# A two-direction selective scan over rows and columns: partitions as 32 channels by 4 state groups, and du times B by 32x32 matmuls on a diagonal mask

### What does this kernel compute?

```python
x = silu(causal_conv(x, conv_w, conv_b))          # 4 taps
xdbl = jnp.einsum('bld,ed->ble', x, xp_w)         # dt, B, C from x
delta = jax.nn.softplus(jnp.einsum('blr,dr->bld', dt, dt_w) + dt_b)
A = -jnp.exp(A_log)
def step(h, inp):                                 # u is the x above
    u_t, d_t, B_t, C_t = inp
    dA = jnp.exp(d_t[..., None] * A)
    h = dA * h + (d_t * u_t)[..., None] * B_t[:, None, :]
    y = jnp.einsum('bdn,bn->bd', h, C_t)
    return (h, y)
y = (scan of step) + u * D
y = y * silu(z)
return jnp.einsum('bld,cd->blc', y, out_w)
...
x_rec = 0.5 * (xr + xc)                           # rows and columns, each the mean of both directions
out = silu(group_norm(x_rec)) + x                 # then a 3x3 mean filter and a 1x1 convolution, residual
```

### What does the change do?

A partition is now one of 32 channels with one of 4 groups of states, and the 4 states of a group lie one behind the other in the free dimension. A unit is a direction, a pair of sequences and a slice of 32 channels; its scan runs over 2 sequences x 4 states x 128 steps. Delta is copied to the four groups by DMA (32 a tile), and ScalarE reads it from SBUF and writes the decay to SBUF for a whole direction ahead. Du is transposed by TensorE; B comes as a product with u as the weights and is laid on a diagonal mask by VectorE (`make_bm`), and 32 matmuls a unit, of 32 x 32 weights by 128 columns, give du times B in PSUM, where the scan reads it. The three-way split, the ring and `mulb` are gone. GpSimd multiplies in place into one of 8 buffers, and C comes as four products a direction, copied by ScalarE. The input comes in a window per tile; for the columns, the image is transposed through TensorE to a DRAM scratch during the row tiles. The result of each tile is stored to DRAM, and both halves are loaded and added at the end of the image. The delta product of the next tile moves from step 3 to step 0 of a tile. The 64 tiles of an image are one pipeline in place of two of 32.

```diff
+SLICES = 4
+BLOCKS = 4
+STEP = 32
...
-    return unit // 8, (unit // 2) % 4, (2 * (unit % 2), 2 * (unit % 2) + 1)
+    return unit // 8, (unit // 4) % 2, unit % 4
...
+        delta4 = sb("delta4", [P, 2, SLICES, TOK])
+        Cb = sb("Cb", [P, 2, SEQS, SLICES, L])
+        Bm = sb("Bm", [P, 2, BLOCKS, STATES, STEP])
+        duT = sb("duT", [P, 2, BLOCKS, P])
         u = sb("u", [P, 2, 2, TOK])
         delta = sb("delta", [P, 2, TOK])
-        parts = sb("parts", [P, 3, 2, 2 * TOK], BF16)
-        ring = sb("ring", [3 * 32, 4, 2, TOK], BF16)
-        Bb = sb("Bb", [P, 2, TOK])
-        Cb = sb("Cb", [P, 2, TOK])
+        du = sb("du", [P, 2, TOK])
...
-        pd = ctx.enter_context(nc.psum_tensor("pd", [P, 2, 2, 512], F32))
-        pu = ctx.enter_context(nc.psum_tensor("pu", [P, 2, 512], F32))
-        py = ctx.enter_context(nc.psum_tensor("py", [P, 512], F32))
-        pre = ctx.enter_context(nc.psum_tensor("pre", [P, 512], F32))
+        pb = ps("pb", [P, 2, 2, 512])
+        py = ps("py", [P, 512])
+        pre = ps("pre", [P, 512])
+        pc = ps("pc", [P, 512])
+        pt = ps("pt", [P, 512])
+        decay = big[:, 0:DEC].rearrange("p (d h s n t) -> p d h s n t", d=2, h=SLICES, s=SEQS, n=SLICES)
+        hid = big[:, DEC:DEC + 8 * 2 * TOK].rearrange("p (v g) -> p v g", v=8)
+        xrec = big[:, FINAL:FINAL + PIX]
+        first_steps = big[:, 0:DEC].rearrange("p (a t) -> p a t", t=L)[:, :, 0:1]
...
+                start(b, b * PER_IMAGE)
+                body(b, Tile(b, 0, 0, 0))
+                with eng.Fori(0, LOOP) as k:
+                    body(b, Tile(b, 2 * k + 1, 1, k))
+                    body(b, Tile(b, 2 * k + 2, 2, k + 1))
+                for i in range(2 * LOOP + 1, TILES + 1):
+                    body(b, Tile(b, i, i, i // 2))
+                with eng.Fori(0, LOOP) as k:
+                    body(b, Tile(b, 2 * k + TILES + 1, TILES + 1, k + TILES // 2))
+                    body(b, Tile(b, 2 * k + TILES + 2, TILES + 2, k + TILES // 2 + 1))
+                for i in range(TILES + 2 * LOOP + 1, PER_IMAGE):
+                    body(b, Tile(b, i, i, i // 2))
+                flush(b, b * PER_IMAGE + PER_IMAGE)
+                yield b
...
+            def spread_delta(m, d):
+                for h in range(SLICES):
+                    for c in range(SLICES):
+                        sp.dma_start(delta4[32 * c:32 * c + 32, d, h, :],
+                                     delta[32 * h:32 * h + 32, d, :]).then_inc(delta4_loaded[d][h], 16)
...
+            def store_out(b, i, o, m):
+                sp.wait_ge(out_read, m + 1)
+                rows = acc[bass.ds(b, 1), o].rearrange("a c r w -> (a c) r w")[:, bass.ds((i - TILES * o) * SEQS, SEQS), :]
+                sp.dma_start(rows, ostage[:].rearrange("p (s t) -> p s t", s=SEQS)).then_inc(out_stored, 16)
...
-            def spread(n, unit, tensor, bank, q):
-                d, j, _ = unit_parts(unit)
-                if tensor == 1 and q == 0:
-                    pe.wait_ge(ring_loaded[j], n * 96 + 48 * d + 48)
-                return pe.matmul(bank, sel_s[:, q, :], ring[:, j, tensor, :], start=True, stop=True)
-            def spread_du(n, unit, first):
-                if not (first and unit == 0):
-                    pe.wait_ge(mulb_done, n * UNITS + unit)
-                for k, q in enumerate(unit_parts(unit)[2]):
-                    mm = spread(n, unit, 1, pu[:, k, :], q)
-                mm.then_inc(du_ready, 1)
...
+            def turn_du(d):
+                for k in range(BLOCKS):
+                    mm = pe.transpose(pt[:, k * P:(k + 1) * P], du[:, d, k * P:(k + 1) * P], ident[:, :])
+                mm.then_inc(turn_ready, 1)
+            def fill_bt(o, par, d):
+                for k in range(BLOCKS):
+                    mm = pe.matmul(pt[:, k * STATES:(k + 1) * STATES], u[:, par, d, k * P:(k + 1) * P], B_w[:, o, :],
...
+            def product(n, unit, first):
+                d, sp, h = unit_parts(unit)
+                if unit == 0 or unit == 8:
+                    pe.wait_ge(duT_ready, n * 2 + d + 1)
...
+                pe.sem_inc(banks_taken)
+                for k in range(BLOCKS):
+                    for s2 in range(2):
+                        r = 32 * (2 * sp + s2)
+                        to = pb[:, unit % 2, s2, :].rearrange("p (n t) -> p n t", n=SLICES)
+                        for c in range(SLICES):
+                            mm = pe.matmul(to[32 * c:32 * c + 32, :, STEP * k:STEP * k + STEP],
+                                           duT[r:r + 32, d, k, 32 * h:32 * h + 32],
+                                           Bm[r:r + 32, d, k, 4 * c:4 * c + 4, :], start=True, stop=True,
+                                           skip_group_check=True)
+                mm.then_inc(b_ready, 1)
+            def state_sum(n, group):
...
+                pe.wait_ge(mulc_done, n * UNITS + 4 * group + 4)
+                for nh in range(SLICES):
+                    for h in range(SLICES):
+                        v = hid[:, 4 * (group % 2) + h, :].rearrange("p (s n t) -> p s n t", s=2, n=SLICES)[:, :, nh, :]
+                        mm = pe.matmul(py[32 * h:32 * h + 32, 2 * sp * L:2 * sp * L + 2 * L], sum_s[:, :],
+                                       v[:, :, L - 1::-1] if d else v, start=False,
+                                       stop=(group == 3 and nh == SLICES - 1), skip_group_check=True)
                 mm.then_inc(hc_used, 1)
...
+                    product(n, s, t.first)
+                    if s == 0 and t.has1:
+                        pe.wait_ge(u_ready, m + 1)
+                        if t.first:
+                            pe.wait_ge(z_read, n + 1)
...
+            def exps(o, n, d, k):
+                h, nh = k // SLICES, k % SLICES
+                if nh == 0:
+                    act.wait_ge(delta4_loaded[d][h], (n + 1) * 64)
+                step = delta4[:, d, h, :].rearrange("p (s t) -> p s t", s=SEQS)[:, :, 1:L]
+                act.activation(decay[:, d, h, :, nh, 1:L], step, ACT.Exp,
+                               scale=A_s[:, o, h, nh:nh + 1]).then_inc(exp_done, 1)
...
-            def mulb(n, unit, first):
-                d = unit_parts(unit)[0]
-                if unit % 8 == 0:
-                    dve.wait_ge(bc_read, n * 4 + 2 * d + 1)
-                dve.wait_ge(du_ready, n * UNITS + unit + 1)
-                if not (first and unit < 4):
-                    dve.wait_ge(mulc_done, n * UNITS + unit - 3)
-                dve.tensor_tensor(hid[:, unit % 4, :, :], pu[:, :, :],
-                                  Bb[:, d, :].unsqueeze(1).to_broadcast([P, 2, TOK]), ALU.mult).then_inc(mulb_done, 1)
...
+            def scan(n, unit, first):
+                d, sp, h = unit_parts(unit)
+                if unit % 4 == 0 and not (first and unit < 8):
+                    dve.wait_ge(hc_used, n * 4 + unit // 4 - 1)
+                if sp == 0:
+                    dve.wait_ge(exp_done, n * 32 + 16 * d + 4 * h + 4)
+                dve.wait_ge(b_ready, n * UNITS + unit + 1)
+                a = decay[:, d, h, 2 * sp:2 * sp + 2, :, :].rearrange("p s n t -> p (s n t)")
+                dve.tensor_tensor_scan(hid[:, unit % 8, :], a, pb[:, unit % 2].rearrange("p s t -> p (s t)"), 0.0,
...
+            def make_bm(n, d, used):
+                dve.wait_ge(bt_ready, n * 2 + d + 1)
+                dve.wait_ge(b_ready, used)
+                dve.tensor_tensor(Bm[:, d, :, :, :].rearrange("p k n t -> p (k n) t"),
+                                  pt[:, 0:BLOCKS * STATES].unsqueeze(2).to_broadcast([P, BLOCKS * STATES, STEP]),
+                                  sum_s[:, :].unsqueeze(1).to_broadcast([P, BLOCKS * STATES, STEP]),
+                                  ALU.mult).then_inc(bm_ready, 1)
...
+                v = hid[:, unit % 8, :]
+                pool.tensor_tensor(v, v, Cb[:, d, 2 * sp:2 * sp + 2, :, :].rearrange("p s n t -> p (s n t)"),
+                                   ALU.mult).then_inc(mulc_done, 1)
...
+                dve.wait_ge(r_loaded, (b + 1) * 64)
+                for c in range(8):
+                    v = chunk(xrec, c).rearrange("p (r w) -> p r w", w=W)
+                    cols = col_all[:, :, CR * c:CR * c + CR].rearrange("p w r -> p r w")
+                    dve.tensor_tensor(v, v, cols, ALU.add).then_inc(sum_done, 1)
```

More of the change, by code:

```diff
@@ L118, in build @@
         w_pe = sem("dt_product_ready")
[L119 to L126, removed]
+        window_loaded = [sem(f"window_loaded_{k}") for k in range(2)]
+        zeros_ready = sem("zeros_ready")
+        delta4_loaded = [[sem(f"delta4_loaded_{d}_{h}") for h in range(SLICES)] for d in range(2)]
+        xin_loaded = sem("xin_loaded")
+        xt_stored = sem("xt_stored")
+        out_stored = sem("out_stored")
         conv_ready = sem("conv_ready")
@@ L129, in build @@
         dpre_ready = sem("dpre_ready")
-        bc_ready = sem("bc_ready")
+        turn_ready = sem("turn_ready")
+        bt_ready = sem("bt_ready")
```

(185 more changed lines are left out.)

655 lines of the change are left out of this document (267 added, 388 removed).

### What did one profiled run look like?

The page is one execution under the profiler, slowest core; times in us unless marked ns, Lnnn a source line. Parts: engine busy times, 40 slices in busy tenths (PEclk is TensorE's granted clock), DMA queues, the critical chain, the costliest instruction groups (busy, mean ns, idle before and its releaser), DMA issues.

```text
span 36642.6 us, 345247 instructions
## 1 busy us (share of the span) xinstructions
PE 24955.8 (68%) x81172; PEld 6023.6 (16%) x81172; DVE 33929.8 (93%) x22612; ACT 18380.0 (50%) x27347; POOL 25151.9 (69%) x10756
## 2 busy tenths in 40 slices
PE   6667666676666766667666676666766667666676
PEld 1111111111111111111111111111111111111111
DVE  9989999899999999989999899998999989999899
ACT  5545455454554545545455454554545545455454
POOL 6767667676676766767667676676766767667676
PEclk8888888888888888888888888888888888888888
DMA  1111111111111111111111111111111111111111
GB/s 33 23 27 23 27 35 23 26 23 27 34 23 26 23 27 34 23 26 23 27 34 23 26 23 28 33 24 27 23 28 33 24 26 23 28 33 23 26 23 29
DMA packets 1041026, 980.40 MB, mean 27 GB/s; under 512 B 200944, under 2 KB 1021824, under 8 KB 1022176
## 3 DMA queue, kind: packets, MB, share of 16 engines
q1 hardware_dynamic: 1040608, 975.75, 12.8%
HBM read 135.56 MB, written 33.55 MB: 5 GB/s over the span
## 4 chain that ended last, share of the span: by engine, by line
DVE 36%; issue 30%; POOL 17%; PE 15%; DVEq 1%; DMA 1%; ACT 0%; POOLq 0%; SPq 0%; ACTq 0%
DVE hid L730 19%; POOL hc L992 12%; DVE hid L722 10%; PE pre L355 4%; PE py L400 4%; PE pre L356 3%; PE pd L380 2%; POOL tmp L1013 2%; DVE tmp L757 2%; POOL u L998 2%; DVE tmp L753 1%; PE pd L520 1%; DVE zs L748 1%; DMA xp<-in_x_dram 1%; POOL zs L1002 1%
## 5 line engine op out<-in xcount | busy, mean ns | idle before, releaser
L992 POOL TENSOR_TENSOR hc<-hid,Cb 128x1024 f32<-128x1024 f32 x8192 | 20144.5, 2476 | 9499.8 <-PE py L400 9281.8
L730 DVE TENSOR_TENSOR_SCAN hid<-pd,hid 128x1024 f32<-128x1024 f32 x8192 | 18645.7, 2276 | 6.2
L540 ACT ACTIVATE pd<-pd,A_s 128x508 f32<-128x508 f32 x16384 | 10062.0, 653 | 9236.7 <-PE pd L380 9236.6
L380 PE MATMUL pd<-ring,sel_s 96*128 96x512 bf16 x16384 | 5816.8, 442 | 8227.1 <-DVE hid L730 8223.8
L722 DVE TENSOR_TENSOR hid<-pu,Bb 128x1024 f32<-128x1024 f32 x8192 | 9862.6, 1204 | 367.9 <-PE pu L380 363.5
L380 PE MATMUL pu<-ring,sel_s 96*128 96x512 bf16 x16384 | 5616.9, 428 | 2400.5 <-DVE hid L722 2220.8
L400 PE MATMUL py<-hc,sum_s 128*32 128x512 f32 x32768 | 5857.7, 796 | 91.8 <-POOL hc L992 91.4
L380 PEld LDWEIGHTS pd<-ring,sel_s 96*128 96x128 bf16 x16384 | 1126.2, 101 | 12337.2 <-DVE hid L730 11938.1
L380 PEld LDWEIGHTS pu<-ring,sel_s 96*128 96x128 bf16 x16384 | 1339.6, 104 | 9445.6 <-issue 5187.0
L737 DVE TENSOR_SCALAR tmp<-pre,chan_s 128x512 f32<-128x512 f32 x960 | 714.2, 744 | 1507.2 <-PE pre L356 1507.2
L602 ACT ACTIVATE parts<-delta 128x1016 bf16<-128x1016 f32 x512 | 537.8, 1050 | 3104.8 <-DVE delta L761 3104.8
(11 more groups left out here) (117 smaller groups left out, 20569.7 us busy)
## 6 DMA issues: line engine op xcount, KB each, us to landing
ring<-parts SPq DMA_DIRECT2D x12288, 64.0 KB, 2.0
xp<-in_x_dram SPq DMA_DIRECT2D x32, 1536.0 KB, 23.6
xp<-in_x_dram SPq DMA_DIRECT2D x8, 4096.0 KB, 26.5
xp<-in_x_dram SPq DMA_DIRECT2D x16, 2048.0 KB, 20.4
out_dram<-xrec SPq DMA_DIRECT2D x64, 512.0 KB, 5.2
xp<-in_x_dram SPq DMA_DIRECT2D x32, 512.0 KB, 8.6
xrec<-in_convT_dram SPq DMA_DIRECT2D x2, 256.0 KB
xp<-xp SPq DMA_DIRECT2D x16, 32.0 KB, 1.9
```

The lines of the kernel that those rows point to most:

```text
L380: return pe.matmul(bank, sel_s[:, q, :], ring[:, j, tensor, :], start=True, stop=True)
L540: act.activation(v, v, ACT.Exp, scale=A_s[:, o, 4 * j + q:4 * j + q + 1]).then_inc(exp_done, 1)
L730: dve.tensor_tensor_scan(h, pd[:, unit % 2].rearrange("p g t -> p (g t)"), h, 0.0, ALU.mult, ALU.add).then_inc(scan_done, 1)
L992: pool.tensor_tensor(hc[:, unit % 4], hid[:, unit % 4, :, :], Cb[:, d, :].unsqueeze(1).to_broadcast([P, 2, TOK]), ALU.mult).then_inc(mulc_ ...
```

### How fast was the old version?

| | before |
|---|---|
| median of 3 launches | 36666.03 us |
| lowest and highest | 36654.64 and 36668.76 us |
| the profiled launch, its time and its span | 36644.38 us, 36642.6 us |
| mean granted TensorE clock | 0.843 of full speed |
| VectorE busy | 33929.8 us, 93% |
| GpSimd busy | 25151.9 us, 69% |
| TensorE matmuls busy | 24955.8 us, 68% |
| ScalarE busy | 18380.0 us, 50% |
| chain that ended last | VectorE 36%, issue 30%, GpSimd 17%, TensorE 15% |

### Faster or slower?

The edit cost 3.9% of the run time.

The kernel after takes 38071.35 us (median of 4 launches, 38067.95 to 38087.16), the kernel before, on the same chip, 36660.33 us (36647.87 to 36668.76). The ratio is 1.0386, with a 95% interval of 1.0368 to 1.0404: slower by 3.9%. The forecast was 33,100 us, with 30,000 to 38,000 as the range.

What follows compares the result with a forecast made beforehand. The prediction took VectorE to bound the kernel before, busy 64.6 of 67.5 us a tile. Afterwards 512 tiles x 60 us plus 8 image ends x 300 us sum to 33,100 us, range 30,000 to 38,000.

Steps and rivals of the forecast that it cites:

- VectorE's load: Tile loop: VectorE, busy 64.6 us a tile before, keeps about 49 us after multiplies by B, last split step and copy go.
- The small matmuls: TensorE, tile loop: 512 matmuls of 32x32 weights by 128 columns, 128 quartets at 0.265 us, cost 34 us a tile.
- TensorE as a whole: Tile loop: TensorE comes to 65 us a tile, or 48 us if the two row groups also overlap.
- The way to a slower kernel: TensorE, tile loop: each quartet pays its weight load, 0.36 us; TensorE needs 77 us a tile, kernel about 41,800 us.
- something between, partly hidden ... about 60 us a tile: Tile loop: TensorE between 48 and 65 us, partly hidden, plus one new stall of some 5 us, gives about 60 us.
- The stall on u: Step 0 of a tile: the delta product waits for u, made after GpSimd's last multiply; some 5 us a tile.
- The ends of an image: End of each image: about 260 us before, plus about 40 us to reload both partial results; 300 us each, eight times.

### Why was the prediction wrong?

**The outcome.** The kernel became 3.9% slower (38,071 against 36,660 us) although VectorE, the engine that bound it, lost 7,800 us of work (33,930 to 26,122 us busy). The main cause is the order of work in TensorE's queue: waits and lumps of other matmuls stand ahead of the product (32 small matmuls) that each scan needs, and with room for only one product ahead of the scan in progress VectorE idled 21.5 of the 71.2 us of a tile, where it had idled 3.6 of 68.4. Shown by moving two delta products from steps 0 and 1 to steps 2 and 3 of a tile, with the softplus work behind them: the kernel took 35,033 us, 4.5% under the kernel before. With the sums over the states also divided over two steps it took 34,498 us, 5.9% under it, with the same instructions on every engine.

**VectorE's load: met, in part by luck.** The prediction left it about 49 us a tile after the multiplies by B, the last step of the split and the copy had gone and the two on the mask had come. It is 49.7 us. But the terms named (64.6 before, less 19.3, 2.9 and 0.7 for what goes, and 4.8 for what comes) add up to 46.5, not 49. What they lacked is above all the product of delta and u, 3.3 us a tile in place of 1.2: it is two instructions now, and the first takes 2.65 us beside a multiply of GpSimd. The multiply on the mask, priced at 2.4 us from the row of the multiply by B, takes 2.27.

**The small matmuls: overpriced.** A quartet, four matmuls side by side on the four column groups, was priced at 0.265 us, a quarter of a quartet of four times the columns; that made 34 us a tile, or half if the row groups overlap. A unit of eight quartets takes 1.15 us at the high clock, 0.144 a quartet, so they do overlap; with the stretches at the low clock it is 22.0 us a tile (308.75 us of product in 1,000 us, which are 14.05 tiles). TensorE as a whole is busy for 57.5 us a tile, inside the 48 to 65 that was forecast. The way to a slower kernel that was named, small matmuls that don't pipeline and cost 0.36 us a quartet, is not what happened: with 8 matmuls of 512 columns in place of 32 of 128 in each unit, and so a quarter of the instructions, the kernel still took 37,778 us. The 64 records of a unit end 1.15 us after the first began and the last lasts 0.27, so they start (1.15 - 0.27) / 63 = 0.014 us apart in the mean.

The Trainium skill, "TensorE: Matmul & The Clock Gate", section "The mechanism" (Part 3), says that matmuls on different 32x32 tiles of the array run at the same time and start about 4 ns apart. By that the overlap was to be expected, and this case's trace agrees that they overlap; the starts are 14 ns apart in the mean, not 4, with weight loads among them.

**The step that failed: that the loads of the two engines hide one another ("something between, partly hidden ... about 60 us a tile").** From 49 us of VectorE and 48 to 65 us of TensorE the prediction took the tile to be near the larger of the two, with one stall of 5 us added. Even with the measured load of TensorE, 57.5 us, that makes 62.5, and the tile takes 71.2. The two don't hide one another that way. VectorE's work is uneven, with 5.4 us of other operations behind scan 4 and none behind scans 0 to 3; TensorE's is uneven too, and its lumps (the B product, a C product and a sum in step 3, 3.7 us even at the high clock; a C product and a sum in step 10, about 3.0) fall just where VectorE has only a scan of 2.28 us, and in the tile of the trace they took 5.4 and 5.2 us, mostly at the low clock. So TensorE waits for VectorE in one half of a tile (3.9 us at step 8) and VectorE for TensorE in the other, and the tile of 71.2 us is longer than either load. Dividing the sums alone took the kernel to 36,683 us, 1,388 us less. The kernel before didn't have this: a scan had a multiply by B of 1.20 us beside it at every step, and TensorE had time to spare, for it waited for VectorE 498 us in 1,600, 21 us a tile.

**The stall on u: seen, but undersized, and its second effect missed.** Forecast 5 us a tile; VectorE idled 7.0 us ahead of scans 1 and 2. And while TensorE waits for u, 5.9 us, its granted clock falls from 1.00 to 0.50, from the 2.4 to the 1.2 GHz level, for 10.3 us: the next product takes 1.96 us in place of 1.15, and the delta products 2.08 in place of 1.13. With the stretches behind its other waits TensorE is at the low level for 27 of the 72 us of that tile. It also kept ScalarE from its copies of C, for which TensorE waited another 2.0 us at step 3, and so fed the idle time ahead of scan 4. Without it that idle time fell from 5.95 to 3.58 us even though a delta product had come to stand there.

**The ends of an image: overpriced.** The forecast was 300 us each. An image takes 38,071 / 8 = 4,759 us and 64 tiles 64 x 71.08 = 4,549 (the mean of rows and columns over all images), which leaves 210; before it was 4,580 - 64 x 68.39 = 203. The reload is there (VectorE waits 55 us for it in one image end), but there is one start of the pipeline in place of two; what each of them is worth wasn't taken apart. Together the ends hardly changed; the tiles make 64 x 2.69 = 172 of the 179 us that an image grew by. The prediction had 260 us for the ends before, because it took all tiles to last the 67.5 us of a window that holds rows alone.

**Left open.** The two moves take 3,573 us off, from 38,071 to 34,498, and the forecast was 33,100; 12.4 us of idle time a tile are left. How much of it more lookahead would take away wasn't tried: all 8 PSUM banks are in use. Nor was a product with fewer columns, so what TensorE's amount of work costs beside its order isn't known.

### What carries over to other kernels?

When work moves off the engine that binds, lay out the new loads of both engines step by step, not only their sums: an operation that another engine waits for every 2.3 us can have no wait ahead of it in its queue, and no lump longer than the consumer's own work of that step, if only one result is buffered. A product for the next tile belongs at a step where its input has been ready for some time, and long groups of matmuls are best cut over the steps where the consumer has other work. Price a wait on TensorE twice, as the time and as the lower clock in the matmuls behind it: here 5.9 us of waiting, and then 1.96 us in place of 1.15 for a product.

Check too that a window of the trace stands for the whole: here one with tiles of rows alone made a tile 0.8 us too short, and the ends of an image 50 us too long.

### What did the runs show of the hardware?

- **Matmuls of 32x32 on different row and column groups overlap.** In the kernel before, four fp32 matmuls of 512 columns on the four column groups took 1.06 us. Eight of 512 columns, on two row groups as well, took 1.09, and the same columns as 32 matmuls of 128, with four times the weight loads, 1.15.
- **A wait that no engine causes.** About once in two tiles, which is one pass of the loop, TensorE stood still ahead of the first product, for up to 4.2 us:

```profile
10129.63 1.77 PE L444 MATMUL pb<-Bm,duT 32*32 32x128 f32 x64 [4.06 <-issue]
```

  The two pages' rows of the queue that brings instructions, before and after:

```profile
q8 instruction: 150, 2.46, 0.0%
```

```profile
q8 instruction: 5317, 87.11, 1.0%
```

  With a quarter of the small matmuls the queue moved 36.78 MB, and the waits fell from 98.6 to 14.0 us in 4,000 us. The kernel before shows none among the waits of its tiles (9,700 to 11,300 us). In the kernel after, the wait costs little, for the one for u stands behind it and is shorter by it (1.31 us in place of 5.9). The Trainium skill, "Runtime: NRT & Kernel Launch", section "Instruction fetch mechanics", says that a taken branch to instructions that are not in the engine's small buffer forces a fetch before work goes on; the place of the wait agrees, but no run changed the loop alone.
- **VectorE and GpSimd hold each other up on operands in SBUF.** The step `log1p` of VectorE took 1.23 us while GpSimd was idle, and in the kernel with the delta products moved, beside GpSimd's multiplies, 3.27 us, while two of those took 5.67 in place of 4.7 us:

```profile
10059.25 3.27 DVE L825 TENSOR_TENSOR tmp<-tmp 128x1024 f32<-128x1024 f32 x1
```

```profile
10055.76 5.67 POOL L1003 TENSOR_TENSOR big<-big,Cb 128x1024 f32<-128x1024 f32 x2 [2.59 <-DVE big L800]
```

  The times fit turns better than a shared rate. GpSimd's second multiply there ended at 10061.43, and `log1p`, which began at 10059.25, at 10062.52, 1.09 us behind it. The same in the kernel after, where VectorE's product of delta and u comes twice, the first time beside a multiply of GpSimd (2.4 us alone):

```profile
10018.09 3.24 POOL L1000 TENSOR_TENSOR big<-big,Cb 128x1024 f32<-128x1024 f32 x1 [4.99 <-DVE big L797]
```

```profile
10019.24 2.65 DVE L830 TENSOR_TENSOR du<-delta,u 128x512 f32<-128x512 f32 x1
...
10024.00 0.66 DVE L830 TENSOR_TENSOR du<-delta,u 128x512 f32<-128x512 f32 x1
```

  GpSimd ends at 10021.33, and the first `du` 0.55 us later, about what it takes alone. The scan, with one operand in PSUM, took 2.28 us in every kernel, with GpSimd beside it or not.
